# Three score buffers, one value bank, one bank for all small products, and a fourth strided sum on VectorE ahead of the denominators

### Which function is being tuned?

```python
q = proj(features, Wq, bq); k = proj(features, Wk, bk); v = proj(features, Wv, bv)   # (16, 2304, 32)
kb = concatenate([k[:1], k[:-1]]); vb = concatenate([v[:1], v[:-1]])   # the image before
ka = concatenate([k[1:], k[-1:]]); va = concatenate([v[1:], v[-1:]])   # the image after
def attend(kk, vv):
    a = softmax(einsum('nqd,nkd->nqk', q, kk), axis=-1)
    y = einsum('nqk,nkd->nqd', a, vv)
    return (einsum('nqd,cd->nqc', y, Wz) + bz).transpose(0, 2, 1).reshape(n, c, h, w)
x = attend(kb, vb) + attend(ka, va) + features
t = tokens(x)
t = t + linear_attention(layernorm(t))      # x (K'V) per head, 8 heads of 32
t = t + experts(layernorm(t))               # 32 experts, each takes its top 8 tokens
```

### What does the change do?

- There are three score buffers instead of two, and scores of tile t + 3 are issued when the exponential of tile t is done.
- The values' product has one bank instead of two. ScalarE copies it to SBUF (`keep_values`) after the first exponential of the next superblock, and TensorE's first value product of a superblock waits for that copy.
- The two banks of the units become one, and the denominators and the output projection become units in the same bank. Every unit waits for the reader of the unit ahead of it.
- VectorE sums its three partial sums into `acc_m` in a fourth strided reduction, so the products with ones take two parts instead of four.
- The reciprocal is written to PSUM beside the denominators. The places of the units in the plan are moved by a few tiles.

```diff
+AHEAD = 3
-DEN_AT, PROJECT_AT = 4, 11
-        acc_v = [sb(f"acc_v{b}", [P, SB]) for b in range(BATCHES)]
+        acc_v = sb("acc_v", [P, BATCHES, SB])
+        acc_m = sb("acc_m", [P, SB])
-        recip, y_one = sb("recip", [P, QG]), sb("y_one", [P, QG])
+        y_raw, y_one = sb("y_raw", [P, QG]), sb("y_one", [P, QG])
-        s_ps = [ps(f"s_ps{b}", [P, 2, 512]) for b in range(2)]
-        y_ps = [ps(f"y_ps{b}", [P, 512]) for b in range(2)]
-        u_ps = [ps(f"u_ps{b}", [P, 512]) for b in range(2)]
+        s_ps = [ps(f"s_ps{b}", [P, 2, 512]) for b in range(AHEAD)]
+        y_ps, u_ps = ps("y_ps", [P, 512]), ps("u_ps", [P, 512])
...
+        SHIFT_AT = ((7, 9, 19, 24, 26, 29), (70, 72, 74, 78, 80, 86))
         for j in range(2):
             for u, (kind, what) in enumerate(shift_units):
-                plan.append((j * PAIR_TILES + 9 + 32 * u // UNITS, kind, (1 - j, u, what), "v"))
-
-        IN_AT, SUM_AT, CENTRE_AT, SQUARE_AT = (15, 63), (20, 68), (22, 70), (27, 76)
-        VAR_AT, RSTD_AT, NORM_AT, BACK_AT = (34, 83), (39, 88), (42, 93), (46, 98)
+                at = SHIFT_AT[j][u] if sample else SHIFT_AT[j][0] + 28 * u // UNITS
+                plan.append((at, kind, (1 - j, u, what), "v"))
+
+        IN_AT, SUM_AT, CENTRE_AT, SQUARE_AT = (13, 64), (20, 70), (22, 71), (27, 76)
+        VAR_AT, RSTD_AT, NORM_AT = (34, 84), (38, 87), (41, 89)
+        BACK_AT = ((48, 50, 52), (92, 96, 98))
+        DEN_AT, PROJECT_AT = 5, 11
...
-        plan += [(46, "gram", (), "v"), (49, "gram_v", (), "a"), (52, "mix", (), "v")]
-        plan += [(57 + 2 * c, "mixed", (c,), "v") for c in range(NCH)]
-        plan += [(104 + 2 * c, "logits", (c,), "v") for c in range(COLS // 2 // LCH)]
+        plan += [(44, "gram", (), "v"), (46, "gram_v", (), "a"), (54, "mix", (), "v")]
+        plan += [((56, 60, 62)[c], "mixed", (c,), "v") for c in range(NCH)]
+        plan += [(103 + 2 * c, "logits", (c,), "v") for c in range(COLS // 2 // LCH)]
+        plan += [(sbi * KT + DEN_AT, "den", (sbi,), "v") for sbi in range(SBS)]
+        plan += [(sbi * KT + PROJECT_AT, "z", (sbi,), "v") for sbi in (0, NSB + 1, NSB + 2)]
...
         def wait_bank(pe, n, i):
 
-            former = plan[i - 2]
...
+            if plan[i - 1][3] == "v":
+                pe.wait_ge(read_v, n * L_V + (UNITS + reads_before(i, "v")))
             else:
-                pe.wait_ge(read_a, n * L_A + seen)
+                pe.wait_ge(read_a, n * L_A + reads_before(i, "a"))
...
         def denominators(pe, n, sbi):
 
-            _, _, bank, acc = before(sbi)
-            pe.wait_ge(sum_v, n * SUM_V + (BATCHES * sbi + 2))
+            pe.wait_ge(merged, n * SBS + (sbi + 1))
             pe.wait_ge(add_g, n * ADD_G + (SUMS * sbi + RING // 2))
-            for i, part in enumerate(acc):
+            for i, part in enumerate(before(sbi)[2]):
                 for g in range(4):
-                    last = nc.tensor.matmul(bank[g * CI:(g + 1) * CI, QG:2 * QG], ones[:, :], part[:, g * QG:(g + 1) * QG],
-                                            start=i == 0, stop=i == BATCHES, skip_group_check=True)
-            last.then_inc(den_done, 1)
+                    last = nc.tensor.matmul(u_ps[g * CI:(g + 1) * CI, 0:QG], ones[:, :], part[:, g * QG:(g + 1) * QG],
+                                            start=i == 0, stop=i == 1, skip_group_check=True)
+            return last
...
-                    if tp == PAIR_TILES - 2:
+                    if tp == PAIR_TILES - AHEAD:
                         pe.wait_ge(row_in[1 - j], n * 16 + (j + 2) * 16)
-                    scores(j if tp < PAIR_TILES - 2 else 1 - j, (tp + 2) % PAIR_TILES)
+                    scores(j if tp < PAIR_TILES - AHEAD else 1 - j, (tp + AHEAD) % PAIR_TILES)
...
                     if kt == 0:
-                        pe.wait_ge(y_free, n * SBS + (sbi + 1))
+                        pe.wait_ge(y_copied, n * SBS + (sbi + 1))
...
+        def keep_values(act, n, sbi):
+
+            act.wait_ge(pv_done, n * IMG_TILES + (sbi * KT + RING))
+            act.wait_ge(y_done, n * SBS + (sbi + 1))
+            nc.scalar.activation(y_raw[:, :], y_ps[:, 0:QG], ACT.Copy).then_inc(y_copied, 1)
...
-                                         s_ps[t % 2][:, :, 0:HALF], ACT.Exp).then_inc(exp_done, 1)
+                                         s_ps[t % AHEAD][:, :, 0:HALF], ACT.Exp).then_inc(exp_done, 1)
+                    if t % KT == 0:
+                        keep_values(act, n, t // KT)
                     for i, unit in enumerate(plan):
-                        if unit[0] == t - 2 and unit[3] == "a":
+                        if unit[0] == t - 1 and unit[3] == "a":
                             read_by_scalar(act, n, i)
...
+        def wait_den(engine, n, sbi):
+
+            i = unit_at("den", sbi % SBS)
+            engine.wait_ge(unit_ready, n * L + (UNITS + i + 1 - (L if sbi < 0 else 0)))
...
-                            pool.wait_ge(den_done, n * SBS + (sbi + 1))
+                            wait_den(pool, n, sbi - 1)
...
+        def normalise(dve, n, sbi):
+
+            j, s, _ = before(sbi)
+            den, recip = u_ps[:, 0:QG], u_ps[:, QG:2 * QG]
+            count = n * SBS + (sbi + 1)
+            if worst is not None:
+                dve.wait_ge(worst_done, count)
+                nc.vector.tensor_tensor(worst[:, :], worst[:, :], den, ALU.max).then_inc(worst_done, 1)
+            nc.vector.reciprocal(recip, den).then_inc(recip_done, 1)
+            dve.wait_ge(recip_done, count)
+            dve.wait_ge(y_copied, count)
+            y_out = y_sum[:, s, :] if j == 0 else y_one[:, :]
+            nc.vector.tensor_tensor(y_out, y_raw[:, :], recip, ALU.mult).then_inc(y_done, 1)
+            dve.wait_ge(y_done, count + 1)
+            dve.sem_inc(read_v, 1)
+            if j == 1:
+                nc.vector.tensor_tensor(y_sum[:, s, :], y_sum[:, s, :], y_one[:, :], ALU.add).then_inc(y_summed, 1)
...
                         dve.wait_ge(exp_done, n * IMG_TILES + t)
-                        dve.wait_ge(den_done, n * SBS + (sbi + 2))
-                        nc.vector.tensor_reduce(acc_v[done % BATCHES][:, :],
+                        if done % BATCHES == 0:
+                            dve.wait_ge(merged, n * SBS + (sbi + 1))
+                        nc.vector.tensor_reduce(acc_v[:, done % BATCHES, :],
                                                 probs_v[:, low:low + BATCH, :].rearrange("p r i -> p i r"),
                                                 AX.X, ALU.add).then_inc(sum_v, 1)
-                    if kt == DEN_AT + 2:
-                        normalise(n, sbi)
-                    if kt == PROJECT_AT + 1 and before(sbi)[0] == 1:
-                        residual(n, sbi)
+                        if done % BATCHES == BATCHES - 1:
+                            dve.wait_ge(sum_v, n * SUM_V + (done + 3))
+                            wait_den(dve, n, sbi)
+                            nc.vector.tensor_reduce(acc_m[:, :], acc_v[:, :, :].rearrange("p r i -> p i r"),
+                                                    AX.X, ALU.add).then_inc(merged, 1)
```

More of the change, by code:

```diff
@@ L284, in attend, with unit_at @@
         L_A = L - L_V
-        assert L % 2 == 0 and plan[-1][3] == plan[-2][3] == "v"
-        def bank_of(i):
-            return u_ps[(UNITS + i) % 2]
+        assert plan[-1][3] == "v"
+        def unit_at(kind, sbi):
+            return next(i for i, x in enumerate(plan) if x[1] == kind and x[2][0] == sbi)
         def reads_before(i, engine):
@@ L436, in unit_products @@
                                             start=True, stop=True, skip_group_check=True)
+            elif kind == "den":
+                last = denominators(pe, n, what[0])
+            elif kind == "z":
+                last = out_project(pe, n, what[0])
             last.then_inc(unit_ready, 1)
@@ L444, in scores @@
                 for g in range(4):
-                    last = nc.tensor.matmul(s_ps[t % 2][g * CI:(g + 1) * CI, b, 0:HALF],
+                    last = nc.tensor.matmul(s_ps[t % AHEAD][g * CI:(g + 1) * CI, b, 0:HALF],
                                             k[j][:, kt * P + g * CI:kt * P + (g + 1) * CI], q[j][:, cols],
@@ L452, in before @@
             m = (sbi - 1) % SBS
[L453 removed]
+            return m // NSB, m % NSB, (acc_m, acc_g[m % 2])
         def projected(n, sbi):
@@ L474, in out_project @@
                 h, e = divmod(g, 2)
-                last = nc.tensor.matmul(bank[h * C:(h + 1) * C, e * QG:(e + 1) * QG], w_z[:, g, :], y_sum[:, s, :],
+                last = nc.tensor.matmul(u_ps[h * C:(h + 1) * C, e * QG:(e + 1) * QG], w_z[:, g, :], y_sum[:, before(sbi)[1], :],
                                         start=True, stop=True, skip_group_check=True)
-            last.then_inc(z_ready, 1)
+            return last
         @block.tensor
@@ L483, in _ @@
             for h in range(HEADS):
```

(56 more changed lines are left out.)

53 lines of the change are left out of this document (11 added, 42 removed).

### What does the profiler show before the change?

One profiled execution on the slowest core, in us unless ns is written; L12 is line 12 of the kernel. 1 busy time (PEld: TensorE's weight loads), 2 busy tenths in 40 slices (PEclk: granted clock), 3 DMA queues, 4 the chain that ended last, 5 costly groups with the idle time before them and its releaser, 6 DMA issues. The chain is left out here.

```text
span 2159.4 us, 87147 instructions
## 1 busy us (share of the span) xinstructions
PE 1926.6 (89%) x34968; PEld 1104.9 (51%) x34968; DVE 1493.2 (69%) x1332; ACT 1543.5 (71%) x2243; POOL 1525.4 (71%) x818
## 2 busy tenths in 40 slices
PE   8499999999999999999999999989999999999666
PEld 4255555555555555555555555555555555555343
DVE  5467767676768677676767677767767676768654
ACT  6377777777777777777777777777877777777330
POOL 0077877777888878787778788877877787878210
PEclk9799999999999999999999999999999999999678
DMA  9701111111110111111111110111111111110365
GB/s 263 234 14 35 53 35 53 35 53 35 42 35 32 35 36 53 35 53 35 53 35 42 35 46 22 46 42 35 53 35 53 35 53 36 42 33 33 132 254 177
DMA packets 51121, 132.77 MB, mean 61 GB/s; under 512 B 10827, under 2 KB 11723, under 8 KB 49931
## 3 DMA queue, kind: packets, MB, share of 16 engines
q1 hardware_dynamic: 50459, 125.86, 19.0%
q10 hardware_dynamic: 240, 0.88, 0.1%
HBM read 77.89 MB, written 38.63 MB: 54 GB/s over the span
## 5 line engine op out<-in xcount | busy, mean ns | idle before, releaser
L619 POOL TENSOR_TENSOR sampled_acc_g<-sampled_acc_g,sampled_probs_g 128x768 f32<-128x768 f32 x672 | 1259.5, 1874 | 205.9 <-ACT sampled_probs_g L574 171.0
L768 DVE TENSOR_REDUCE sampled_acc_v<-sampled_probs_v 128x768 f32<-128x2304 f32 x288 | 809.0, 2809 | 274.3 <-PE sampled_y_ps L466 264.7
L445 PE MATMUL sampled_s_ps<-sampled_q,sampled_k 97*32 97x384 f16 x13840 | 900.0, 335 | 78.4 <-ACT sampled_probs_g L574 60.8
L574 ACT ACTIVATE sampled_probs_g<-sampled_s_ps 128x768 f32<-128x768 f32 x864 | 701.3, 812 | 210.7 <-PE sampled_s_ps L445 182.0
L574 ACT ACTIVATE sampled_probs_v<-sampled_s_ps 128x768 f32<-128x768 f32 x864 | 699.5, 810 | 175.9 <-PE sampled_s_ps L445 144.8
L445 PEld LDWEIGHTS sampled_s_ps<-sampled_q,sampled_k 97*32 97x32 f16 x13840 | 320.0, 97 | 403.4 <-ACT sampled_probs_g L574 199.3
L522 PE MATMUL sampled_y_ps<-sampled_probs_g,sampled_v 128*32 128x192 f32 x6912 | 452.2, 335 | 0.0
L522 PE MATMUL sampled_y_ps<-sampled_probs_v,sampled_v 128*32 128x192 f32 x6912 | 451.8, 336 | 0.0
L619 POOL TENSOR_TENSOR sampled_acc_g<-sampled_probs_g 128x768 f32<-128x768 f32 x96 | 175.3, 1826 | 192.4 <-ACT sampled_probs_g L574 192.4
L522 PEld LDWEIGHTS sampled_y_ps<-sampled_probs_g,sampled_v 128*32 128x32 f32 x6912 | 199.2, 112 | 123.6 <-issue 56.8
L522 PEld LDWEIGHTS sampled_y_ps<-sampled_probs_v,sampled_v 128*32 128x32 f32 x6912 | 199.0, 112 | 102.4 <-issue 29.8
(11 more groups left out here) (157 smaller groups left out, 1436.3 us busy)
## 6 DMA issues: line engine op xcount, KB each, us to landing
t_all<-sampled_t_now SPq DMA_DIRECT2D x17, 576.0 KB, 3.3
sampled_q<-qk_hi SPq DMA_DIRECT2D x66, 144.0 KB, 2.7
sampled_k<-qk_hi SPq DMA_DIRECT2D x66, 144.0 KB, 3.2
sampled_v<-v_scr SPq DMA_DIRECT2D x33, 288.0 KB, 3.8
x_in<-in_x SPq DMA_DIRECT2D x32, 288.0 KB, 4.5
sampled_feat<-in_x SPq DMA_DIRECT2D x32, 288.0 KB, 4.3
x_tok_scr<-sampled_x_tok SPq DMA_DIRECT2D x16, 576.0 KB, 4.9
out<-sampled_f_later SPq DMA_DIRECT2D x32, 288.0 KB, 4.3
```

The lines of the kernel that those rows point to most:

```text
L445: last = nc.tensor.matmul(s_ps[t % 2][g * CI:(g + 1) * CI, b, 0:HALF], k[j][:, kt * P + g * CI:kt * P + (g + 1) * CI], q[j][:, cols], star ...
L574: nc.scalar.activation(probs_of(t).rearrange("p (b i) -> p b i", b=2), s_ps[t % 2][:, :, 0:HALF], ACT.Exp).then_inc(exp_done, 1)
L619: nc.gpsimd.tensor_tensor(acc[:, :], first, probs_of(t), ALU.add).then_inc(add_g, 2 if kt == 3 else 1)
L768: nc.vector.tensor_reduce(acc_v[done % BATCHES][:, :], probs_v[:, low:low + BATCH, :].rearrange("p r i -> p i r"), AX.X, ALU.add).then_inc ...
```

### How long did it take before?

| | before |
|---|---|
| median of 3 runs | 2165.64 us (2160.34 to 2168.0) |
| the profiled execution, its own time | 2161.14 us |
| its span | 2159.4 us |
| mean granted TensorE clock | 0.954 of full speed |
| TensorE matmul busy | 1926.6 us (89%) |
| VectorE busy | 1493.2 us (69%) |
| ScalarE busy | 1543.5 us (71%) |
| GpSimd busy | 1525.4 us (71%) |

### Did it help?

Slower: a run takes 17.3% more time than it did.

The changed kernel took 2539.28 us (median of 4 runs, 2534.47 to 2543.58) against 2164.87 us of the kernel before (4 runs): a ratio of 1.1731, with a 95% interval of 1.1697 to 1.1764. That is 374 us more, where 80 us less was forecast. The profiled execution has a span of 2532.8 us.

The account below looks back on a forecast made before the run. The TensorE-ScalarE hand-over with only two score buffers was taken to bound the image loop. 2165 - 40 (products) - 80 (third buffer) + 40 (costs) gave about 2,085 us, with 8 chances in 10 between 1,995 and 2,180 us.

Parts of the forecast that it names:

- the cost of the single bank: TensorE waiting for each reader with one bank for all units, denominators holding it through the reciprocal: about 35 us given back.
- the strongest way to the slower side: VectorE at 86% becomes the pace, TensorE stalls about 1.5 us more per denominator set: near 2,200 us; slower, chance 0.19.
- no engine is full: Image loop, 1000 to 2010 us: VectorE busy for 72%, ScalarE 76%, GpSimd 79%, so none was taken as full.
- The third score buffer: TensorE and ScalarE ride over each other's units and sums: a quarter to a third of 287 us, some 80 us saved.
- the fourth sum fills VectorE's waits for the denominators: On VectorE, 96 more sums of 2.8 us, 270 us, go mostly into 244 us of waiting for TensorE's denominators.
- 63 us of products: On TensorE, 16 of 24 products go, 0.65 us a set over 97 sets; perhaps 40 us lies on the path.
- VectorE's share: VectorE's busy share in the image loop rises from 72% to about 86%, the highest of the readers.

### Why was the prediction wrong?

**The main cause.** TensorE stood still, because the plan's small products and the denominators shared one PSUM bank, and each waited for the reader of the one ahead. Before, the small products alternated between two banks, and the denominators lay in the free half of a value bank. Undone one after the other, the parts of the change add up to its 374 us (each is rounded):

- back to two score buffers: 12 us (2539 to 2527 us);
- a bank of its own for the denominators and the output projection: 141 us (to 2386 us);
- a second bank for the other small products: 63 us (to 2324 us);
- the fourth sum taken out: 123 us (to 2201 us);
- what is left against the kernel before: 36 us.

The kernels of 2527 and 2386 us were timed once each. So the banks are the largest part, 204 us, and the fourth sum is the second. Taken out of the changed kernel by itself, with the single bank kept, the sum was worth 150 us (2539 to 2390 us).

**The first step that failed is the cost of the single bank, "about 35 us" in the sum.** The prediction had named it also as the strongest way to the slower side, as 1.5 us more at each of some 100 sets of denominators, near 2,200 us, and as a stall it came out, larger. In the changed kernel a set of denominators, the maximum, a reciprocal of 1.36 us, a multiplication and the release follow each other on VectorE, while the next unit stood one to three tiles behind. The trace has it at one set:

```profile
1201.36 0.50 PE L471 MATMUL sampled_u_ps<-sampled_acc_g,sampled_ones 128*32 128x192 f32 x8
...
1201.93 0.35 DVE L700 TENSOR_TENSOR worst<-worst,sampled_u_ps 128x192 f32<-128x192 f32 x1 [1.02 <-PE sampled_u_ps L471]
...
1202.20 1.36 DVE L701 RECIPROCAL sampled_u_ps<-sampled_u_ps 128x192 f32<-128x192 f32 x1
...
1203.60 0.35 DVE L705 TENSOR_TENSOR sampled_y_one<-sampled_y_raw,sampled_u_ps 128x192 f32<-128x192 f32 x1
...
1204.06 0.23 PEld L391 LDWEIGHTS sampled_u_ps<-sampled_k,sampled_q 96*128 96x128 f16 x4 [1.95 <-DVEq L707]
```

The set's last products start at 1201.36, and the next unit's weight load starts at 1204.06, after an idle 1.95 us. From the end of the last products to the end of the multiplication it is 2.1 to 2.5 us on average at four of an image's six sets, and 3.9 and 4.5 us at those of tiles 23 and 41, where VectorE comes late (worked out from the trace). Summed over the span, TensorE waited 224 us for this release, in 95 waits, 2.4 us each, and 85 us for readers of shift units. What was put at some 35 us was worth 204 us when the banks were given back. The prediction also read "no engine is full" from the shares of three engines: TensorE was busy for 928 of the 1010 us of the stretch, 92%. That left little room to hide a stop of TensorE, though how much of a stop was hidden was not measured. The Trainium skill ("Perfetto Trace Analysis", section "Matmuls") says: "Independent matmul groups should rotate through different PSUM banks so the ACT/DVE evacuation of one overlaps the next group's matmuls"; the runs agree, with 204 us for taking the separate banks away.

**The third score buffer, 80 us of the 287 us in which ScalarE waits for scores, gave nothing:** 2527 us with two buffers and 2539 us with three, both with the single bank. Each engine works its list in order, so at a unit whose bank is held TensorE also holds back all scores behind the unit. The stops of 2 to 4 us are longer than a tile (117.7 us an image, or 1.1 us a tile, before), which would explain why one more tile of scores does not cover them; that is argued and not shown. What the buffer would be worth without these stops no run shows, since its two banks are those that the units and the values gave up. ScalarE's waits for scores rose from 327 to 397 us over the span. Its earlier reads of the units are not the reason: with them a tile later the kernel took 2509 us (one run), 30 us less.

**That the fourth sum fills VectorE's waits for the denominators was right for the kernel before and wrong for this one.** Put alone into the kernel before, the sum made it 1.1% faster, 2141 us, and the idle time ahead of the partial sums fell from 274 to 46 us. The forecast of that part had the right sign: 63 us of products were to go and 40 us of it to be kept; TensorE's busy time with ones fell by 59 us, and the kernel took 25 us less. In the changed kernel the sum stands at the end of every superblock, and at tiles 71 and 89 things that TensorE waits for come right behind it: the readers of the shift units of tiles 70 to 74, and the normalisation that was moved from tile 93 to 89 with its first transposes at tile 92 instead of 98. With the banks given back and the sum in, moving the normalisation, its transposes and the logits back returned 62 of the 123 us. The other half sits at tiles 84 to 89, where VectorE is behind its list and TensorE waits 1.92 us for the output projection's input. Of that wait 1.5 us are one addition of VectorE that took 1.90 us instead of 0.36 us while sums of GpSimd ran. Whether the sum's place, VectorE's load in that stretch or this meeting with GpSimd is to blame there was not separated. The step that failed: 270 us of work were set against 244 us of waits over the whole loop, as if a sum could be served anywhere, without asking at which tile each stands and who waits behind it.

**The clock had no term.** Right behind one of these stops the granted clock falls; three stretches of the changed kernel (length, then busy times of TensorE, its weight loads, VectorE, ScalarE and GpSimd, and the granted clock third from the end):

```profile
1201.00:1216.00 15.00, 11.95 (x255) 7.17 (x243) 11.90 (x11) 10.19 (x17) 10.78 (x6) 1.00 0.01 2
1216.00:1221.00 5.00, 1.36 (x28) 0.49 (x24) 4.87 (x3) 1.67 (x3) 1.97 (x2) 1.00 0.00 2
1221.00:1224.00 3.00, 2.95 (x35) 1.67 (x39) 1.01 (x1) 2.23 (x4) 0.18 (x1) 0.54 0.00 0
```

TensorE was busy for 1.36 of 5 us, and in the three that follow 0.54 was granted, near the lower level of 1.2 GHz. The mean clock fell from 0.954 to 0.915. The stops at the single bank did not by themselves lower it: without the fourth sum, with the single bank kept and 224 us of the loss still there, it was 0.948 to 0.956 in four executions. What the lower clock cost by itself was not measured; it lies inside the amounts above.

**VectorE's share** was forecast at 86% and is 72% in the stretch from 1000 to 2010 us. It never was the pace; it was late at a few places.

### What carries over to other kernels?

Before two uses of PSUM are joined in one bank, write down for each use the chain from its last product to its release (2.7 us in the set of denominators shown, from 1201.36 to 1204.06) and the next user's distance on TensorE's list. What the distance doesn't cover is a stop of TensorE, and here it was paid at each set, though VectorE was idle for 28% of the time. A deeper buffer did not help with stops that sit in the order of the producer's own list. Work added to an engine with idle time can still cost where somebody waits right behind it, so look at the tile, not at the share: the same sum saved 25 us under one plan and cost 123 us under another.

### What did the runs show of the hardware?

An addition of 192 elements a partition with both inputs in SBUF, which took 0.36 us at another place, took 1.52 us while a sum of GpSimd ran:

```profile
1203.60 1.82 POOL L637 TENSOR_TENSOR sampled_acc_g<-sampled_acc_g,sampled_probs_g 128x768 f32<-128x768 f32 x1 [0.50 <-ACT sampled_probs_g L584]
...
1204.11 1.52 DVE L709 TENSOR_TENSOR sampled_y_sum<-sampled_y_sum,sampled_y_one 128x192 f32<-128x192 f32 x1 [0.16 <-DVE sampled_y_one L705]
...
1228.18 0.36 DVE L709 TENSOR_TENSOR sampled_y_sum<-sampled_y_sum,sampled_y_one 128x192 f32<-128x192 f32 x1 [0.16 <-DVE sampled_y_one L705]
```

It ended 0.2 us behind GpSimd's sum (1205.63 against 1205.42). In the trace of the kernel before, 48 of the 49 such additions began during a sum of GpSimd, and each of them ended 0.21 to 0.22 us behind it. The Trainium skill ("SBUF — State Buffer", section "SBUF: two separate sides") has a VectorE instruction with two SBUF inputs and a GpSimd instruction that reads SBUF share one port pair, which whichever starts first holds for its whole length while the other waits; the trace agrees. The mean of the 49 additions rose from 689 ns before to 1041 ns in the changed kernel, which is 17 us of VectorE's time. In the kernel with the banks given back and the fourth sum kept (2324 us) the slow addition, 1.89 us on average, stands in the chain that the output projection at tile 83 waits for, in each of the sixteen images.
